# W2 loaded and 512 tokens streaming in the networks' way down, with the result turned back by transposes

**Profiler page.** One profiled execution on the slowest core, in us unless ns is written; L12 is line 12 of the kernel. 1 busy time (PEld: TensorE's weight loads), 2 busy tenths in 40 slices (PEclk: granted clock), 3 DMA queues, 4 the chain that ended last, 5 costly groups with the idle time before them and its releaser, 6 DMA issues. The chain is left out here.

```text
span 1617.2 us, 23476 instructions
## 1 busy us (share of the span) xinstructions
PE 1481.0 (92%) x8615; PEld 1220.3 (75%) x8615; DVE 1156.0 (71%) x2273; ACT 698.6 (43%) x1303; POOL 540.9 (33%) x528
## 2 busy tenths in 40 slices
PE   8876749999995799999998999999998999989997
PEld 6443648999994666666646888888887889979996
DVE  6673987575103788878746878787885888999995
ACT  1144214555553232222222333333346777777774
POOL 2412014555563222222310211000005555547666
PEclk7877669999997999999999999999999999999999
DMA  6534838999984111111014000000203100000001
GB/s 208 234 133 145 265 115 245 272 298 274 280 235 101 52 40 39 40 40 39 27 52 131 1 27 27 27 27 27 66 14 105 34 27 14 1 1 27 22 19 40
DMA packets 122306, 152.41 MB, mean 94 GB/s; under 512 B 13728, under 2 KB 90056, under 8 KB 121168
## 3 DMA queue, kind: packets, MB, share of 16 engines
q1 hardware_dynamic: 108400, 129.42, 24.4%
q0 software_dynamic: 9216, 12.59, 4.4%
q10 hardware_dynamic: 4576, 8.90, 1.6%
HBM read 116.50 MB, written 33.60 MB: 93 GB/s over the span
## 5 line engine op out<-in xcount | busy, mean ns | idle before, releaser
L2535 POOL TENSOR_TENSOR ff_hid_lo<-ff_hid,ff_hid_hi 128x512 fp32r<-128x512 f32 x128 | 171.5, 1343 | 162.4 <-ACT ff_hid_hi L2450 161.1
L1307 PE MATMUL h_ps<-xT,w 128*128 128x128 f32 x1536 | 204.3, 288 | 1.1 <-ACT xT L960 1.1
L1307 PEld LDWEIGHTS h_ps<-xT,w 128*128 128x128 f32 x1536 | 191.2, 199 | 9.5 <-issue 9.5
L2787 PE MATMUL ff_down<-ff_w_hi,ff_hid_hi 128*128 128x256 f32 x512 | 147.0, 287 | 7.0 <-POOL ff_hid_lo L2535 4.5
L2788 PE MATMUL ff_down<-ff_w_lo,ff_hid_hi 128*128 128x256 f32 x512 | 145.5, 284 | 0.0
L2789 PE MATMUL ff_down<-ff_w_hi,ff_hid_lo 128*128 128x256 f32 x512 | 145.4, 284 | 0.0
L1421 PE MATMUL k_ring<-w_hi,hT_hi 128*128 128x512 f32 x256 | 119.1, 465 | 10.0 <-DVE hT_lo L1633 3.7
L1857 PE MATMUL k_acc<-wide_rows,hk 128*128 128x512 f32 x256 | 119.8, 600 | 2.5 <-ACT wide_rows L1787 2.5
L1141 DVE TENSOR_TENSOR yT<-yT_ps,b2T 128x256 f32<-128x256 f32 x48 | 20.3, 424 | 133.8 <-PE yT_ps L1321 130.7
L2233 PE MATMUL q_out_ps<-kv_sums,wide_rows 128*128 128x256 f32 x512 | 115.6, 379 | 0.0
L1421 PE MATMUL q_ring<-w_hi,hT_hi 128*128 128x512 f32 x256 | 109.6, 428 | 4.8 <-PEq L99 2.8
(11 more groups left out here) (458 smaller groups left out, 3531.5 us busy)
## 6 DMA issues: line engine op xcount, KB each, us to landing
w<-in_L_ffn_W_dram SPq DMA_DIRECT2D x48, 1024.0 KB, 6.1
w<-in_L_ffn_W_dram SPq DMA_DIRECT2D x48, 256.0 KB, 8.8
expert_sum_dram<-f_zero SPq DMA_DIRECT2D x8, 1024.0 KB, 14.5
x<-in_L_attn_x_dram SPq DMA_DIRECT2D x4, 1024.0 KB, 13.2
h_dram<-hg SPq DMA_DIRECT2D x8, 512.0 KB, 2.9
h_dram<-hk SPq DMA_DIRECT2D x8, 512.0 KB, 5.9
hq<-h_dram SPq DMA_DIRECT2D x8, 512.0 KB, 3.9
y_dram<-hq SPq DMA_DIRECT2D x8, 512.0 KB, 3.1
```

The source lines that it names most:

```text
L1307: last = pe.matmul(h_ps[:, e % 2, s * KD + c, :], w1[:, ring_slot(e % RING), s, k, c::KD], xT[:, e % 2, k, :], start=(k == 0), stop=(k == ...
L2535: pool.tensor_tensor(hid_lo[:, m % PARTS, :], hid[:, m % WHOLES, :], hid_hi[:, m % PARTS, :].bitcast(F32), ALU.subtract).then_inc(part_low, 1)
L2787: pe.matmul(into, hid_hi[:, m % PARTS, tile], high[:, c, :], start=(c == 0 and j % 2 == 0), stop=False)
```

**Old kernel.**

| what | us |
|---|---|
| time, median of 3 runs | 1617.41 (1613.82 to 1619.51) |
| span of the profiled execution, beside the times of the three runs | 1617.2; 1619.51, 1617.41, 1613.82 |
| TensorE matmul busy in the span | 1481.0 (92%) |
| VectorE busy | 1156.0 (71%) |
| ScalarE busy | 698.6 (43%) |
| GpSimd busy | 540.9 (33%) |
| first to last start of the matmuls into ff_down | 1227.7 to 1610.2 |

**Computes.**

```python
# network 1 (batches of 1024 tokens), D = 256, DFF = 1024
h = elu(out1 @ W1 + b1)                       # 256 -> 1024
y = layernorm(out1 + (h @ W2 + b2), ln2_g, ln2_b)   # 1024 -> 256
x = x + ga * y
# network 2, on h = layernorm(x) * (1 + cb) + sb
hidden = h @ W1 + b1
q = hidden + (cos(t) * wr + sin(t) * wi) * wi * sin(t + 0.1 * hidden) * 0.1
x = x + gb * (relu(q) @ W2 + b2)              # 1024 -> 256
```

**Patch.** The way down swaps its operands: a 128x128 block of W2 is loaded and 512 tokens of hidden values stream, six matmuls of 512 columns for each chunk, and the sums come out with features on partitions in two PSUM banks. ScalarE evicts both banks into `ff_yT` once per item (in network 2 with the gate as scale and gate x bias as bias). TensorE transposes `ff_yT` back with eight 128x128 transposes per item into two ring slots, which VectorE then adds to the residual or straight to `x`; GpSimd no longer adds to `x`. The ring has six slots in place of five, `down` two banks in place of three. In network 2 the result is taken one step later, `scale_rows` and `finish` move to later steps, and the gate and bias are loaded by columns.

```diff
-RINGS, BANKS = 5, 3
+RINGS = 6
+back_at = lambda n: 5 if n < NG else 6
...
+            if a and c == back_at(a):
+                order += [("back", a - 1, p) for p in range(PAIRS)]
+    order += [("back", ITEMS - 1, p) for p in range(PAIRS)]
...
-        ring, down = t.ps("ff_ring", [P, RINGS, GT]), t.ps("ff_down", [P, BANKS, 2, D])
+        yT = t.sb("ff_yT", [P, KD, GT])
+        ring, down = t.ps("ff_ring", [P, RINGS, GT]), t.ps("ff_down", [P, KD, GT])
...
+                def evict(n):
+                    for i in range(KD):
+                        act.wait_ge(down_done, KD * (n * CF + CF - 1) + i + 1)
+                        if n:
+                            act.wait_ge(full, back_use(n - 1, PAIRS - 1) + 1)
...
+                        if is_elu(n):
+                            act.activation(yT[:, i, :], down[:, i, :], ACT.Copy).then_inc(down_free, 1)
+                        else:
+                            act.activation(yT[:, i, :], down[:, i, :], ACT.Identity, scale=gate_col[:, i, batch(n):batch(n) + 1],
+                                           bias=b2_gate[:, i, batch(n):batch(n) + 1]).then_inc(down_free, 1)
...
-                    pool.tensor_tensor(x, x, b2_gate[:, batch(n):batch(n) + 1, :].to_broadcast([P, G, D]), ALU.add).then_inc(x_shifted, 1)
...
-                    pool.tensor_tensor(x, x, back[:, 2 * p:2 * p + 2, :], ALU.add).then_inc(x_ready, 1)
...
-                    dve.wait_ge(down_done, all_down(n, p))
+                    dve.wait_ge(full, back_use(n, p) + 1)
                     v.sync()
-                    v(dve.tensor_tensor(back[:, 2 * p:2 * p + 2, :], bank(n, p), base[n % 2][:, 2 * p:2 * p + 2, :], ALU.add))
-                    dve.sem_inc(down_free, 1)
+                    v(dve.tensor_tensor(back[:, 2 * p:2 * p + 2, :], back_rows(n, p), base[n % 2][:, 2 * p:2 * p + 2, :], ALU.add))
+                    dve.sem_inc(ring_free, 1)
...
-                    v(dve.tensor_tensor(back[:, 2 * p:2 * p + 2, :], bank(n, p),
-                                        gate[:, batch(n):batch(n) + 1, :].to_broadcast([P, 2, D]), ALU.mult))
+                    dve.tensor_tensor(x, back_rows(n, p), x, ALU.add).then_inc(x_ready, 1)
...
-                    for j in range(G):
-                        into, tile = bank(n, j // 2)[:, j % 2, :], slice(j * P, (j + 1) * P)
-                        pe.matmul(into, hid_hi[:, m % PARTS, tile], high[:, c, :], start=(c == 0 and j % 2 == 0), stop=False)
-                        pe.matmul(into, hid_hi[:, m % PARTS, tile], low[:, c, :], start=False, stop=False)
-                        last = pe.matmul(into, hid_lo[:, m % PARTS, tile], high[:, c, :], start=False, stop=(c == CF - 1 and j % 2 == 1))
+                    for i in range(KD):
+                        if c == 0 and n:
+                            pe.wait_ge(down_free, KD * (n - 1) + i + 1)
+                        cols = slice(i * P, (i + 1) * P)
+                        pe.matmul(down[:, i, :], high[:, c, cols], parts, start=(c == 0), stop=False)
+                        pe.matmul(down[:, i, :], low[:, c, cols], parts, start=False, stop=False)
+                        pe.matmul(down[:, i, :], high[:, c, cols], rest, start=False, stop=(c == CF - 1)).then_inc(down_done, 1)
+
+                def turn_back(n):
+                    pe.wait_ge(down_free, KD * (n + 1))
+                    for p in range(PAIRS):
+                        u = back_use(n, p)
+                        take(u)
+                        for j in range(2):
+                            for i in range(KD):
+                                tile = slice((2 * p + j) * P, (2 * p + j + 1) * P)
+                                last = pe.transpose(slot(u)[:, j * D + i * P:j * D + (i + 1) * P], yT[:, i, tile], g.ident[:])
+                        last.then_inc(full, 1)
...
+                        if m >= CF and m % CF == back_at(m // CF):
+                            turn_back(m // CF - 1)
...
+                turn_back(ITEMS - 1)
```

More of the change, by code:

```diff
@@ L1957, in performer_queries @@
             mk.sem("kv_out_done"), mk.sem("kv_out_ready"))
-        own, gate_in = mk.sem("q_dve"), mk.sem("gate_in")
+        own = mk.sem("q_dve")
         nf = f.early
@@ L1983, in _ @@
                     sp.dma_start(mod[:, b, CA, :], a["L1_attn_ln2_g"].partition_broadcast(P)).then_inc(ln2_in, 16)
-                sp.dma_start(mod[:, :, GB, :], g.mod_dram[1].rearrange("b (s d) -> b s d", s=6)[:, GB, :].partition_broadcast(P)).then_inc(gate_in, 16)
-                sp.wait_ge(gate_in, 16)
                 for n in range(NG):
@@ L2361, in networks @@
     chunk_use = lambda m: use["chunk", m // CF, m % CF]
+    back_use = lambda n, p: use["back", n, p]
     batch = lambda n: n % NG // 2
@@ L2367, in networks @@
         mod = g.modb[:].rearrange("p b (s d) -> p b s d", s=6)
-        gain, b2_gate, gate = mod[:, :, CA, :], mod[:, :, SA, :], mod[:, :, GB, :]
+        gain = mod[:, :, CA, :]
         back, base = mod[:, :, SB, :], (mod[:, :, CB, :], mod[:, :, GA, :])
@@ L2386, in networks @@
         part, b1, offset, angle = wave_tables(g)
-        b2 = t.sb("ff_b2", [P, 1, D])
-        ring, down = t.ps("ff_ring", [P, RINGS, GT]), t.ps("ff_down", [P, BANKS, 2, D])
-        bank = lambda n, p: down[:, (PAIRS * n + p) % BANKS]
-        all_down = lambda n, p: PAIRS * (n * CF + CF - 1) + p + 1
+        gate_col, b2_col, b2_gate = t.sb("ff_gate_col", [P, KD, B]), t.sb("ff_b2_col", [P, KD]), t.sb("ff_b2_gate", [P, KD, B])
+        yT = t.sb("ff_yT", [P, KD, GT])
+        ring, down = t.ps("ff_ring", [P, RINGS, GT]), t.ps("ff_down", [P, KD, GT])
         slot = lambda u: ring[:, u % RINGS, :]
         raw_in, raw2_in, high_done, low_done = mk.sem("ff_raw_in"), mk.sem("ff_raw2_in"), mk.sem("ff_high_done"), mk.sem("ff_low_done")
-        high2_done, low2_done, part_high, part_low, gated = (mk.sem("ff_high2_done"), mk.sem("ff_low2_done"), mk.sem("ff_part_high"),
-                                                             mk.sem("ff_part_low"), mk.sem("ff_gated"))
-        x_shifted = mk.sem("ff_x_shifted")
+        high2_done, low2_done, part_high, part_low = (mk.sem("ff_high2_done"), mk.sem("ff_low2_done"), mk.sem("ff_part_high"),
+                                                      mk.sem("ff_part_low"))
         y_in = [mk.sem("ff_y_in0"), mk.sem("ff_y_in1")]
-        ln1_g_in, b2_in, sines, b2_gated = mk.sem("ff_ln1_g_in"), mk.sem("ff_b2_in"), mk.sem("ff_sines"), mk.sem("ff_b2_gated")
+        ln1_g_in, gate_in, sines, b2_gated = mk.sem("ff_ln1_g_in"), mk.sem("ff_gate_in"), mk.sem("ff_sines"), mk.sem("ff_b2_gated")
         var_ready, rstd_ready, shift_ready, rows_ready = (mk.sem("ff_var_ready"), mk.sem("ff_rstd_ready"), mk.sem("ff_shift_ready"),
@@ L2421, in _ @@
                 sp.dma_start(ln1_g[:, 0, :], a["L1_attn_ln1_g"].partition_broadcast(P)).then_inc(ln1_g_in, 16)
-                sp.dma_start(b2[:, 0, :], a["L1_ffn_b2"].partition_broadcast(P)).then_inc(b2_in, 16)
+                mod_columns = g.mod_dram[1].rearrange("b (s k p) -> s k p b", s=6, k=KD)
+                for k in range(KD):
+                    sp.dma_start(gate_col[:, k, :], mod_columns[GB, k], allow_slow_non_contiguous=True).then_inc(gate_in, 16)
+                sp.dma_start(b2_col[:], columns(a["L1_ffn_b2"]), allow_slow_non_contiguous=True).then_inc(gate_in, 16)
                 sp.dma_start(raw[:], a["L1_ffn_W1"].rearrange("(k p) n -> p k n", p=P)).then_inc(raw_in, 16)
@@ L2487, in sin @@
                                    bias=angle[:, m % CF, batch(m // CF):batch(m // CF) + 1]).then_inc(sine_done, 1)
+                def evict(n):
[3 more added lines that the diff above has]
+                            act.wait_ge(full, back_use(n - 1, PAIRS - 1) + 1)
+                        if n == NG and i == 0:
+                            act.wait_ge(b2_gated, 1)
+                        if is_elu(n):
[3 more added lines that the diff above has]
+                                           bias=b2_gate[:, i, batch(n):batch(n) + 1]).then_inc(down_free, 1)
                 for n in range(ITEMS):
@@ L2494, in _ @@
                         m = n * CF + c
+                        if n and c == LAG:
+                            evict(n - 1)
                         if c == TURN_AT + 1 and not is_elu(n) and n + 1 < ITEMS:
@@ L2519, in _ @@
                 high_part(ITEMS * CF - 1)
+                evict(ITEMS - 1)
             @block.gpsimd
@@ L2552, in _ @@
                         low_part(n * CF + c)
[L2553 to L2556, removed]
+                        if c == back_at(n) + (n == NG) and 1 <= n <= NG:
                             out_power(n - 1)
[L2558 to L2563, removed]
                         if c == (CF - 3 if n else CF - 1) and n + 2 < ITEMS:
                             row_power(n + 2)
-                for p in range(PAIRS):
-                    add_to_x(ITEMS - 1, p)
             @block.vector
@@ L2641, in base_offset, with back_rows @@
```

(54 more changed lines are left out.)

**Predicted.** TensorE was taken to bound the stage: 7.5 to 11.4 us more work, less a 2.5 us wait, plus about 1 us at the end and a microsecond or two of new waits, about +9 us: 1626 us, range 1618 to 1638.

**Effect.** The kernel now needs 1.4% more time.

| | kernel before | changed kernel |
|---|---|---|
| median of the runs, us | 1615.62 (1613.69 to 1619.51) | 1639.43 (1634.93 to 1645.56) |
| ratio to the kernel before | | 1.0145, 95% interval 1.0116 to 1.0175 |
| span of the profiled execution, us | 1617.2 | 1632.5 (that run took 1634.93) |
| first `up` to the end of the span, us | 401.4 | 420.4 |

The change made the kernel 23.8 us slower, where about 9 us had been forecast, and 1.4 us slower than the top of the range. The changed kernel's profiled run is its fastest, so the two spans differ by less than the two medians. From the first `up` to the end, in the stage of the networks, the two traces differ by 19.0 us (420.4 - 401.4).

The account below looks back on a forecast made before the run.

Parts of the forecast that it names:

- TensorE bounds the stage: In the networks' stage TensorE is the limit: busy all 60.00 of 60 us in network 2, at clock 1.00.
- The swap saves 0.04 us for each chunk, 5.1 us: On the way down, six 512-column matmuls replace twelve of 256 columns, saving 0.04 us for each of 128 chunks.
- The transposes cost 12.6 to 16.5 us: Eight added transposes back hold TensorE 0.79 to 1.03 us per item, 12.6 to 16.5 us over sixteen items.
- Net, 7.5 to 11.4 us more work for TensorE: Added transposes less the swap's saving give TensorE 7.5 to 11.4 us more, with no idle time to hide it.
- The wait for VectorE's reading of a bank, 2.5 us, should go, since ScalarE has the room to evict: TensorE's 2.5 us wait for VectorE to read a PSUM bank should vanish, as ScalarE has room to evict.
- Some new waits may add a microsecond or two: New waits, for the eviction or a ring slot, may add a microsecond or two.
- The end grows by about 1 us: After the last matmul, eviction, transposes and adds follow one after the other, adding about 1 us.
- The strongest way to a faster kernel: VectorE and GpSimd keep clear of TensorE, small idle goes, transposes are cheap: about 1611 us; faster by over 0.3%, chance 0.08.

Follow-up runs that it names:

- the second: The changed kernel run again with no edit, beside the kernel before on one chip: 1636.69 us against 1616.47 us, ratio 1.0126.

**Why the prediction was wrong: the eviction was priced by ScalarE's share, not by its place in the queue.**

The main cause of the slowdown is a new standstill of TensorE. The change gives the sums of an item only two PSUM banks, and each must be read by ScalarE before the next item's sums can start in it. ScalarE takes its instructions in the order in which they are written and comes to the banks late, behind four normalising activations (2.06 us) and a chunk's three: TensorE waited 1.14 us for most network 1 items and about 0.38 us for most network 2 items. When only the normalising was moved one step earlier (with the small VectorE step that feeds it), the changed kernel fell from 1636.69 to 1624.65 us, 12.0 of the 20.2 us that separated it from the kernel before on the same chip (1616.47 us). The same move in the kernel before gave nothing (ratio 1.0008, interval 0.9991 to 1.0024), so the waits are the change's own.

By the traces 7.1 of 10.9 us came back in the regular items, where the wait for the eviction went. The other 3.8 us came back at the passage from network 1 to network 2, where the move also took away 3.2 us of waits for the normalised rows and left one wait of 4.87 us for the eviction; what made these 3.8 us is not shown. With a third bank in place of the move, the wait in network 1 fell from 1.14 to 0.34 us in the trace; the total did not clearly follow, and in network 2 TensorE then waited 0.85 us for a slot of the smaller ring. The Trainium skill says in "Perfetto Trace Analysis", section "Matmuls", that independent groups of matmuls should rotate through different PSUM banks so that eviction overlaps the next group; the wait that a third bank shortened agrees.

- *TensorE bounds the stage.* Right of the kernel before, whose items followed each other every 23.44 us with TensorE full, and right as the base of the sum. The changed kernel is not bound so: TensorE was busy 56.57 of 60 us in network 1 (1320 to 1380 us).
- *The swap saves 0.04 us for each chunk, 5.1 us.* Right in kind, somewhat too small: in network 2 a chunk took 2.72 us against 2.82 us. With the normalising moved, a network 1 period was 24.06 us, with 0.79 us each for `turn` and the transposes back, and a network 2 period 24.16 us, with 1.10 and 1.04 us for these. What is left is 0.17 and 0.68 us less than the 23.44 and 23.49 us of before without their `turn` of 0.79 us, an estimate of 6.8 us for eight items of each.
- *The transposes cost 12.6 to 16.5 us.* Right: 0.79 us for eight in network 1 and up to 1.07 us in network 2, together 13.2 us for the fifteen items whose transposes a matmul followed. Leaving out six of eight took 0.67 us off a network 1 item. It took nothing off a network 2 item, whose period rose by 1.11 us; the last section has what was seen there.
- *Net, 7.5 to 11.4 us more work for TensorE.* Right: with the normalising moved, an item took 0.62 us (network 1) and 0.67 us (network 2) longer than before, an estimate of 10.3 us for eight of each. The whole kernel stood 8.2 us above the kernel before then (1624.65 against 1616.47 us); waits at the start of the stage and at the passage between the networks differ as well, so that the two figures come as near as this is in part luck.
- *The wait for VectorE's reading of a bank, 2.5 us, should go, since ScalarE has the room to evict.* This is the step that failed. That wait went, and 11.6 us of waits for ScalarE's eviction came in its place in the changed kernel's first trace. ScalarE did have the room, 44.73 us busy in 60 us of network 2 in the kernel before; it had none at the moment when TensorE wanted the banks.
- *Some new waits may add a microsecond or two.* The term that was mis-sized with it: moving the normalising out of the eviction's way gave back 12.0 us.
- *The end grows by about 1 us.* It grew by about half of that: from the start of the last matmul into `ff_down` to the end of the span the kernel before took 7.0 us (1610.22 to 1617.2) and the changed kernel 7.5 us (1624.98 to 1632.5).
- *The strongest way to a faster kernel* did not come about. More was saved for a chunk than forecast, as it said, but TensorE's idle grew instead of vanishing.

The medians differ by 23.8 us in the first comparison and 20.2 us in the second, while both traces of the changed kernel show 18 to 19 us in the networks' stage. The second median of the changed kernel, 1636.69 us, lies inside the forecast range and the first, 1639.43 us, just above it; the 11 to 15 us that the forecast of 9 us lacks are in both. The runs of the changed kernel spread over 13 us (1632.13 to 1645.56); what differs in the longer ones stays open, since the traces are of two of the shortest.

**What to carry to other kernels.**

An engine that has idle time can still be late: before work is moved to it, find what stands ahead of that work in the engine's order at the moment of need, and count what of it is still to be done then as a wait. When an accumulator loses its spare bank, its reader moves onto the accumulating engine's path, so the reader must come first in its own queue or the bank must stay. A sum of an engine's own work, taken from starts and not from durations, was good to a few microseconds here; the waits were not.

**What the runs showed of the hardware.**

A transpose's recorded duration is 0.27 us, but eight in a row held TensorE for 0.79 us, 0.10 us each, at a granted clock of 1.00.

A VectorE operation on 128x4 values took 0.17 us alone and 1.26 us when it started 0.06 us after a 1.29 us GpSimd operation; both ended within 0.03 us of each other. The Trainium skill's "SBUF — State Buffer", section "Who interferes with whom", tells of a port pair that the two engines share, which a VectorE operation of this kind (`tensor_scalar`) can take, and that the first to start holds for its whole instruction; the trace agrees. With six of eight transposes left out it took 1.26 to 1.29 us in each of six network 2 items, and a kernel with less work for TensorE got a longer period there, 25.59 against 24.48 us. That the one made the other is argued: 1.09 us more for this operation stand beside a rise of 1.11 us, and TensorE waited 0.83 us longer for the eviction.
